# Two of eight half row blocks of a turn: ScalarE's sign of the value minus one for VectorE's clamp, in a two-layer graph kernel

## The chip, the cores and the metric

The kernel runs on one core of one Trainium2 chip. The metric is the device time of one execution in microseconds (us). Three executions of the kernel before took 1476.55, 1482.0 and 1483.78 us, a median of 1482.0 us.

## The reference

The input is `x` (8192 nodes by 64 features, float32) and `adj` (8192 x 8192, int32, 256 MB, whose values are 0 or 1), with a weight matrix, two attention vectors and a bias. Two layers run one after the other, and both read the same adjacency matrix:

```python
# layer 0: keep an edge where adj == 1
h = jnp.maximum(_layernorm(x), 0.0)
x = x + (matmul((adj == 1), h) + h)
# layer 1: keep an edge where adj > 0, softmax over the row
h = jnp.maximum(_layernorm(x), 0.0)
wh = h @ weight_w
e = leaky_relu((wh @ a_src)[:, None] + (wh @ a_dst)[None, :], 0.01)
attention = softmax(where(adj > 0, e, -1e9), axis=1)
x = x + (attention @ wh + bias)
```

So the kernel has to know of each value whether it is one, and whether it is above zero.

## The kernel before, in words

**Stages.** Layer 0 streams the whole matrix through the core once and, while it does, packs it into bits that stay on chip. Layer 1 then works from the bits alone. Layer 0 is 16 turns (`turns`, line 239) of four row blocks of 128 rows. A row block is two halves of 4096 columns, and a half is two quarters of 2048 columns. So a turn has eight halves, r = 0 to 7, and sixteen quarters of 1 MB. One quarter has 128 partitions of 2048 int32.

**A half's way.** SyncE loads its two quarters (line 385) into two of the four slots of `adj_in`: halves with an even r use slots 0 and 1, the others 2 and 3. VectorE's `clamp` (line 440) maps each quarter to fp8 values 0, 1 or 2 in `clamped_adj`, which has one buffer for even and one for odd halves. TensorE's `pack` (line 625) sums values times powers of four into words in PSUM, 32 matmuls of 16 columns. ScalarE's `evacuate` (line 767) copies the words to SBUF as 16-bit integers. VectorE's `unpack` (line 451) makes the fp8 masks of layer 0 and the bits kept for layer 1 out of them. TensorE's `multiply` (line 634, matmuls at 644) multiplies the masks by the features, 32 matmuls of 192 columns. After an odd half ScalarE's `copy_sum` (line 776) takes the sum out of PSUM, and GpSimd adds it to the row block (`add_sum`, line 952).

**Order.** The order is written out by hand, each engine's queue runs in order, and semaphores tie the engines together. At step r VectorE clamps half r+1 and then unpacks half r; TensorE packs half r+1 and then multiplies half r; ScalarE evacuates half r+1. SyncE loads a quarter as soon as the one that was in its slot four quarters before is clamped (line 384).

**Work of the turn before.** Between these steps a turn works on the rows that the turn before finished. VectorE: `centre` at r = 1, `scale` at r = 2, `take_wh` at r = 5 (its first instruction is line 510). ScalarE: `store_x1` at r = 0, `root` at r = 1 (line 791, with a load of its function table), `copy_turned` at 3, `copy_s` at 4, `take_exps` at 5. TensorE: `turn_h` at 3, `project` at 4. GpSimd: `base` at the start, `build` after its third row block.

**Pair turns.** Turns 5 to 12 also do a part of layer 1 ahead of time, as two pairs n = 0 and 1 each: ScalarE's `sign_pair` (line 820), in halves of eight instructions, at r = 0 and 1 for n = 0 and at 2 and 3 for n = 1; VectorE's `spread_pair` at 0 and 4 and `split_pair` (line 573) at 2 and 5; TensorE's `multiply_pair` (line 685) at 3 and 4, then 6 and 7; ScalarE's `copy_pair` (line 829) at 4 and 7; GpSimd's `add_pair` (lines 982, 986); ScalarE's `store_pair` at 6 and, for n = 1, at the very end of the turn. `scale` of a turn precedes `split_pair` of n = 0 on VectorE; `root` precedes the second half of the signs of n = 0 on ScalarE. The other turns are called plain here.

Of the kernel before, what the change touches and what calls it, by code (L numbers as in the profile page):

```python
# [4 lines left out]
F32 = mybir.dt.float32  # L5
# [13 lines left out]
def gnn_two_layers(  # L19
# [42 lines left out]
    DE = D + 1  # L62
    SUPW = SUP * P
    CT = 16
    NCH = T // CT
    NE = 8
    T0 = CT // SUP + 1
# [8 lines left out]
    def done(k):  # L76
        return k + HEAD

    ctx = ExitStack()
    with ctx:  # L80
        def sb(name, shape, dt):
            return ctx.enter_context(nc.sbuf_tensor(name, shape, dt))

        def sem(name):
            return ctx.enter_context(nc.semaphore(name))
# [11 lines left out]
        wh_mean = sb("wh_mean", [P, D], F32)  # L97
        bias_b = sb("bias_b", [P, D], F32)
        flag = sb("flag", [P, 1], I32)
        d_abs = sb("d_abs", [P, 2], F32)  # L100
        psum = ctx.enter_context(nc.psum_tensor("psum", [P, 8, 512], F32))
        x1_dram = nc.dram_tensor("x1_rows", [NS, P, SUP * D], F32, kind="Internal").ap()
# [87 lines left out]
        def wait_apart(eng, s, value):  # L190


            eng.wait_ge(s, value)
            eng.sem_inc(waited[eng.engine], 1)
# [22 lines left out]
        x_in = [sem("x_in0"), sem("x_in1")]  # L217
        adj_landed = [sem(f"adj_landed{k}") for k in range(4)]
        clamped, packed, evacuated = sem("clamped"), sem("packed"), sem("evacuated")
        unpacked, multiplied = sem("unpacked"), sem("multiplied")  # L220
        sum_copied, sum_added = sem("sum_copied"), sem("sum_added")
        consts_ready, v_chain, p_chain = sem("consts_ready"), sem("v_chain"), sem("p_chain")
# [35 lines left out]

        SIGN_AT, SPREAD_AT, SPLIT_AT = ((0, 1), (2, 3)), (0, 4), (2, 5)
        MULTIPLY_AT, COPY_AT, STORE_AT, ADD_AT = ((3, 4), (6, 7)), (4, 7), (6, 8), (2, 3)  # L260

        def first(turn):
            return isinstance(turn, int) and turn == 0

        def last_turn(turn):
            return isinstance(turn, int) and turn == TURNS - 1
# [101 lines left out]
        with nc.Block() as block:  # L368
            @block.sync
            def _(sp):  # L370
                for k in range(2):
                    sp.dma_start(x_all[:, k], x_rows[:, k * HALF:(k + 1) * HALF, :]).then_inc(x_in[k], 16)

                def body(turn, pairs=()):
                    if pairs:
                        sup, j = pairs[0]
                        sp.wait_ge(s_stored, pairs[-1][0] * 16 + 32)
                        sp.wait_ge(pair_signs, done(sup * 2 + j))
                    for n, (sup, j) in enumerate(pairs):
                        sp.dma_start(pair_s[:, n, :], s_pairs[sup, j].broadcast_to([P, 2 * P])  # L380
                                     ).then_inc(pair_s_in, 16)
                    for m in range(4 * NB):

                        sp.wait_ge(clamped, done(turn * (4 * NB) + m + 1 - 4))
                        sp.dma_start(adj_in[:, m % 4, :],
                                     adj_rows[turn * NB + m // 4, :, (m % 4) * QUART:(m % 4 + 1) * QUART]
                                     ).then_inc(adj_landed[m % 4], 16)
                turns(sp, body)

                for s in range(2):  # L390
                    sp.wait_ge(unpacked, done(2 * T - 2 + 2 * s))
                    load_s(sp, s, s)
                sp.wait_ge(x1_stored, 16 * NS)
                sp.wait_ge(wh_stored, 16 * NS + 16)
                sp.wait_ge(s_stored, 16 * NS + 16)

            @block.vector
            def _(dve):
# [127 lines left out]
                def body(turn, pairs=()):  # L526
                    if not isinstance(turn, int):
                        chain.n = turn * LINKS + (count[0] - LINKS)
                    elif turn:
                        chain.n = count[0] + (TURNS - 2) * LINKS  # L530
                    for r in range(2 * NB):
                        if r < 2 * NB - 1:
                            if not (first(turn) and r == 0):
                                clamp(turn, r + 1)
                        elif not last_turn(turn):
                            clamp(turn + 1, 0)
                        unpack(turn, r)
                        if first(turn):
                            if r < 2:
                                norm_early((3, 4)[r], 1)  # L540
                            if r == 3:
                                take_turned_weights()
                            if r == 6:
                                take_w_a()
                        elif r == 1:
                            centre(turn - 1)
                        elif r == 2:
                            scale(turn - 1)
                        elif r == 5:
                            take_wh(turn - 1)  # L550
                        for n, (sup, j) in enumerate(pairs):
                            if r == SPREAD_AT[n]:
                                spread_pair(sup, j)
                            if r == SPLIT_AT[n]:
                                split_pair(sup, j)
                    if first(turn):
                        count[0] = chain.n
# [62 lines left out]
            def _(pe):  # L620
# [3 lines left out]

                def pack(turn, r):
                    n = turn * (2 * NB) + r
                    pe.wait_ge(clamped, done(n * 2 + 2))
                    wait_apart(pe, evacuated, done(n + 1 - 2))
                    for t in range(HALF):
                        last = nc.tensor.matmul(psum[:, r % 2, t * W4:(t + 1) * W4],  # L630
                                                clamped_adj[:, r % 2, t, :], pack4[:, :], start=True, stop=True)
                    last.then_inc(packed, 1)
# [104 lines left out]

            @block.scalar
            def _(act):
                for s in (evacuated, sum_copied, dev_ready, h1_t_ready, s_copied, exp_ready, signs_ready, first_copied,  # L740
                          pair_signs, pair_copied):
                    act.sem_inc(s, HEAD)
                act.sem_inc(s_stored, 16)
# [23 lines left out]
                def evacuate(turn, r):  # L767
                    n = turn * (2 * NB) + r
                    act.wait_ge(packed, done(n + 1))


                    act.wait_ge(unpacked, done(n + 1 - 4))
                    nc.scalar.activation(words4[:, r % 4, :, :].rearrange("p t w -> p (t w)"),  # L773
                                         psum[:, r % 2, :], ACT.Copy).then_inc(evacuated, 1)

                def copy_sum(turn, r):
                    b = turn * NB + r // 2
# [59 lines left out]
                def body(turn, pairs=()):  # L837
                    sup = turn - 1
                    for r in range(2 * NB):
                        if r < 2 * NB - 1:  # L840
                            evacuate(turn, r + 1)
                        elif not last_turn(turn):
                            evacuate(turn + 1, 0)
                        pair_copies(pairs, r)
                        if first(turn) and r == 0:
                            for stage, k in ((2, 1), (3, 1)):
                                norm_early(stage, k)
                        if last_turn(turn) and r == 6:
                            signs(act, 0, 0, 2, 1)
                        if r % 2 == 1:  # L850
                            copy_sum(turn, r)
                        if r == 6 and not last_turn(turn):
                            act.wait_ge(base_built, turn + 1)
                            act.dma_start(x_sup, x_sups[turn + 1]).then_inc(x_landed, 16)
                        if first(turn):
                            continue
                        if r == 0:
                            store_x1(sup)
                        elif r == 1:
                            root(sup)  # L860
                        elif r == 3:
                            copy_turned(sup)
                        elif r == 4:
                            copy_s(sup)
                        elif r == 5:
                            take_exps(sup)
                        pair_steps(pairs, r)
                    pair_steps(pairs, 2 * NB)
# [13 lines left out]

                for stage, k in ((0, 0), (1, 0), (0, 1)):
                    norm_early(stage, k)
                evacuate(0, 0)
                for stage, k in ((2, 0), (1, 1), (3, 0)):
                    norm_early(stage, k)
# [15 lines left out]
            def _(pool):  # L903
# [3 lines left out]
                pool.sem_inc(g_built, HEAD)  # L907
                pool.sem_inc(pair_added, HEAD)

                link(nc.gpsimd.memset(pack4[:, :], 0.0))  # L910
                for k in range(4):
                    for e in range(2):
# [406 lines left out]
```

## Time and profile before

The profiled execution has a span of 1479.6 us from its first to its last instruction; no other time is given for it. The median of the three timed runs is 2.4 us above that.

| Engine | busy, us | share of the span |
|---|---|---|
| TensorE (PE) | 1270.8 | 86% |
| VectorE (DVE) | 1213.6 | 82% |
| ScalarE (ACT) | 857.4 | 58% |
| GpSimd (POOL) | 345.7 | 23% |

Layer 0 takes the first 820 us or so and layer 1 the rest. In layer 0 the 256 loads of 1 MB keep the DMA engines at 92 to 98% over stretches of 100 us; in layer 1 they are at 6% and TensorE is at 97%.

How to read the views: a row of the timeline begins with its start in us from the span's start and its duration in us; then come the engine, the line of the kernel, the operation, output and input, a count (x32 means that 32 alike in a row are merged), and in square brackets the engine's idle time just before it and what ended that. A row of the windows gives a stretch, its length, the busy time of each engine with the number of instructions, the granted TensorE clock as a share of full speed, the busy share of the DMA engines, and GB/s. A row of groups gives line, engine, operation, names, shapes and count, then the busy time in us and the mean duration of one in ns, then idle time before them.

### The profile page before, as it was taken

What the parts mean: (1) busy time and instruction counts of PE and PEld (TensorE: products, weight loads), DVE (VectorE), ACT (ScalarE), POOL (GpSimd) and SP (SyncE); (2) the same over time, 40 slices, a digit from 0 to 9 for tenths busy, and PEclk for the clock granted to TensorE, in tenths of its full rate; (3) what the DMA queues carried; (4) which work ended last, traced back from release to release, by engine and by line L of the source; (5) the groups of instructions that cost most, each with busy time, mean ns of one, the idle gap of its engine ahead of it and who ended that gap; (6) DMA issues with size and microseconds to landing.
All of it is one profiled execution on the core that took longest, in us unless ns stands there. A gap on an engine that the chain in (4) does not pass through costs nothing. (4 is left out here: it accounts for less than half of the span.)

```text
span 1479.6 us, 43884 instructions
## 1 busy us (share of the span) xinstructions
PE 1270.8 (86%) x16613; PEld 1223.8 (83%) x16613; DVE 1213.6 (82%) x2504; ACT 857.4 (58%) x1519; POOL 345.7 (23%) x485
## 2 busy tenths in 40 slices
PE   0677887898789779879787798999999999999997
PEld 0676777788779678778677798999999999998997
DVE  7989989989999999999899777778787766676664
ACT  3222222434534543543222688999989999898992
POOL 3223442343453353154325220000000000000000
PEclk9889889799999999899988999999999999999999
DMA  7799999998899899999999201000110000000000
GB/s 253 288 374 397 385 376 361 350 343 318 318 351 327 321 338 341 312 330 350 356 375 379 81 5 52 23 21 21 25 33 16 9 9 16 16 16 16 2 9 9
DMA packets 77458, 293.07 MB, mean 198 GB/s; under 512 B 31264, under 2 KB 41504, under 8 KB 44592
## 3 DMA queue, kind: packets, MB, share of 16 engines
q1 hardware_dynamic: 55456, 283.17, 52.1%
q10 hardware_dynamic: 21904, 8.51, 2.2%
q8 instruction: 72, 1.18, 0.3%
q14 instruction: 26, 0.21, 0.0%
HBM read 283.20 MB, written 8.45 MB: 197 GB/s over the span
## 5 line engine op out<-in xcount | busy, mean ns | idle before, releaser
L360 PE MATMUL psum<-gparts,arena 128*128 128x195 bf16 x7168 | 619.0, 248 | 15.3 <-issue 12.4
L360 PEld LDWEIGHTS psum<-gparts,arena 128*128 128x128 fp8e4 x7168 | 616.4, 98 | 17.7 <-issue 16.8
L309 ACT ACTIVATE arena<-arena,d_col 128x512 int8<-128x512 f32 x896 | 554.3, 709 | 53.0 <-DVE arena L341 50.0
L644 PE MATMUL psum<-arena 128*128 128x192 bf16 x4096 | 416.2, 268 | 57.3 <-DVE arena L464 50.6
L644 PEld LDWEIGHTS psum<-arena 128*128 128x128 fp8e4 x4096 | 382.2, 107 | 70.7 <-issue 62.9
L446 DVE TENSOR_SCALAR arena<-arena 128x2048 fp8e4<-128x2048 int32 x256 | 327.0, 1311 | 27.0 <-DMA arena<-adj 17.8
L773 ACT ACTIVATE arena<-psum 128x512 uint16<-128x512 f32 x128 | 75.8, 593 | 281.8 <-PE psum L630 197.7
L630 PEld LDWEIGHTS psum<-pack,arena 128*128 128x128 fp8e4 x4096 | 116.1, 96 | 132.2 <-issue 130.8
L630 PE MATMUL psum<-pack,arena 128*128 128x16 bf16 x4096 | 122.0, 170 | 119.3 <-DVE arena L446 119.2
L317 DVE TENSOR_SCALAR arena<-words 128x512 uint16 (+1 forms) x448 | 97.7, 291 | 112.7 <-PE psum L360 108.2
L341 DVE TENSOR_TENSOR arena<-arena 128x2048 uint16<-128x2048 uint16 x112 | 140.7, 1256 | 35.6 <-ACT arena L309 28.7
L344 DVE TENSOR_TENSOR arena<-arena 128x2048 uint16<-128x2048 uint16 x112 | 141.3, 1262 | 3.8
L464 DVE TENSOR_SCALAR arena<-arena 128x512 uint16<-128x512 uint16 x512 | 144.1, 341 | 0.0
L1299 POOL TENSOR_TENSOR arena<-arena,bias_b 128x256 f32<-128x256 f32 x16 | 18.8, 1175 | 522.4 <-DMA arena<-x_rows 494.6
L781 ACT ACTIVATE arena<-psum 128x192 f32<-128x192 f32 x64 | 21.2, 331 | 153.3 <-PE psum L644 153.3
L955 POOL TENSOR_TENSOR arena<-arena 128x64 f32<-128x64 f32 x64 | 29.5, 461 | 321.1 <-ACT arena L781 316.3
L685 PE MATMUL psum<-gparts,words 128*128 128x195 bf16 x1024 | 93.8, 248 | 4.0 <-DVE words L575 4.0
L685 PEld LDWEIGHTS psum<-gparts,words 128*128 128x128 fp8e4 x1024 | 88.8, 98 | 5.0 <-issue 4.8
L948 POOL TENSOR_TENSOR arena<-arena 128x256 f32<-128x256 f32 x48 | 53.3, 1111 | 131.4 <-DMA x_rows<-arena 73.8
L459 DVE SCALAR_TENSOR_TENSOR arena<-arena 128x256 uint32<-128x256 uint32 x128 | 71.3, 557 | 1.0 <-ACT arena L773 0.9
L473 DVE SCALAR_TENSOR_TENSOR words<-arena 128x128 uint32 (+1 forms) x128 | 43.8, 343 | 16.7
L820 ACT ACTIVATE words<-gparts,d_col 128x256 int8<-128x256 f32 x128 | 52.7, 493 | 3.8 <-issue 2.6
(108 smaller groups left out, 776.6 us busy)
## 6 DMA issues: line engine op xcount, KB each, us to landing
arena<-adj SPq DMA_DIRECT2D x256, 1024.0 KB, 7.9
arena<-s_row SPq DMA_DIRECT2D x16, 256.0 KB, 3.4
partial_sums<-gparts ACTq DMA_DIRECT2D x16, 130.0 KB, 5.4
arena<-partial_sums SPq DMA_DIRECT2D x8, 260.0 KB, 2.8
arena<-x ACTq DMA_DIRECT2D x16, 128.0 KB, 13.0
x_rows<-arena ACTq DMA_DIRECT2D x16, 128.0 KB, 5.2
wh_rows<-arena ACTq DMA_DIRECT2D x16, 128.0 KB, 10.8
gparts<-s_row SPq DMA_DIRECT2D x16, 128.0 KB, 4.2
```

The lines of the kernel that those rows point to most:

```text
L309: last = nc.scalar.activation(sign[:, h % 2, k, :], s_rows[:, par, :], ACT.Sign, bias=d_col[:, t:t + 1])
L317: last = nc.vector.tensor_scalar(e16[m], w16, by, 0x4040, op, ALU.bitwise_and)
L341: nc.vector.tensor_tensor(l16, e16, g16, ALU.bitwise_and).then_inc(low_ready, 1)
L344: nc.vector.tensor_tensor(e16, e16, l16, ALU.bitwise_xor).then_inc(masks_ready, 1)
L360: last = nc.tensor.matmul(psum[:, 4 * par + b, g * 3 * DE:(g + 1) * 3 * DE], m[:, slot, (h % 2) * HC + k, b * P:(b + 1) * P].bitcast(FP8), ...
L446: nc.vector.tensor_scalar(clamped_adj[:, r % 2, q * HALF // 2:(q + 1) * HALF // 2, :].rearrange("p t i -> p (t i)"), adj_in[:, 2 * (r % 2) ...
L459: nc.vector.scalar_tensor_tensor(out=any4.rearrange("p t w -> p (t w)"), in0=w32, scalar=1, in1=w32, op0=ALU.logical_shift_right, op1=ALU. ...
L464: last = nc.vector.tensor_scalar(m16[:, :, k, :], words4[:, r % 4, :, :], 6 - 2 * k, 0x4040, ALU.logical_shift_left, ALU.bitwise_and)
L630: last = nc.tensor.matmul(psum[:, r % 2, t * W4:(t + 1) * W4], clamped_adj[:, r % 2, t, :], pack4[:, :], start=True, stop=True)
L644: last = nc.tensor.matmul(psum[:, bank, 0:3 * D], m8[:, t, :], h_parts[:, tt, :, :].rearrange("p c d -> p (c d)"), start=(tt == 0), stop=( ...
L685: last = nc.tensor.matmul(psum[:, 2 + b, g * 3 * DE:(g + 1) * 3 * DE], m[:, t, b * P:(b + 1) * P].bitcast(FP8), gparts[:, t, g, :, :].rear ...
L773: nc.scalar.activation(words4[:, r % 4, :, :].rearrange("p t w -> p (t w)"), psum[:, r % 2, :], ACT.Copy).then_inc(evacuated, 1)
```

## The change

Halves 2 and 6 of each turn are no longer clamped by VectorE. ScalarE computes the sign of the value minus one: -1, 0 or 1 where the clamp gives 0, 1 or 2. The missing one is put back on the packed words: their copy adds 0x5555 as its bias. The halves done by ScalarE count on a semaphore of their own, `compared`; SyncE's loads and TensorE's `pack` wait for whichever of the two applies. ScalarE issues the compare of half r+2 at step r, behind the evacuation of half r+1, `copy_pair` and `copy_sum`, and ahead of `store_x1`, `copy_s` and the pair signs.

```diff
+        COMPARED = (2, 6)
+        CLAMPED = tuple(r for r in range(2 * NB) if r not in COMPARED)
+        def reduced(turn, r):
+            kinds, s = (COMPARED, compared) if r in COMPARED else (CLAMPED, clamped)
+            return s, turn * (2 * len(kinds)) + 2 * kinds.index(r)
...
-                        sp.wait_ge(clamped, done(turn * (4 * NB) + m + 1 - 4))
+                        if m < 4:
+                            s, n = reduced(turn - 1, m // 2 + 2 * NB - 2)
+                        else:
+                            s, n = reduced(turn, m // 2 - 2)
+                        sp.wait_ge(s, done(n + m % 2 + 1))
...
-                            if not (first(turn) and r == 0):
+                            if not (first(turn) and r == 0) and r + 1 not in COMPARED:
                                 clamp(turn, r + 1)
...
-                    pe.wait_ge(clamped, done(n * 2 + 2))
+                    s, k = reduced(turn, r)
+                    pe.wait_ge(s, done(k + 2))
...
-                                         psum[:, r % 2, :], ACT.Copy).then_inc(evacuated, 1)
+                                         psum[:, r % 2, :], ACT.Copy, bias=float(ONES if r in COMPARED else 0)
+                                         ).then_inc(evacuated, 1)
+                def compare(turn, r):
+                    n = turn * (2 * NB) + r
+                    act.wait_ge(packed, done(n + 1 - 2))
+                    for q in range(2):
+                        wait_apart(act, adj_landed[2 * (r % 2) + q], (turn * NB + (r // 2 + 1)) * 16)
+                        nc.scalar.activation(
+                            clamped_adj[:, r % 2, q * HALF // 2:(q + 1) * HALF // 2, :].rearrange("p t i -> p (t i)"),
+                            adj_in[:, 2 * (r % 2) + q, :], ACT.Sign, bias=minus_one[:, :], saturate=False
+                            ).then_inc(compared, 1)
...
                         if r % 2 == 1:
                             copy_sum(turn, r)
+                        if r + 2 in COMPARED:
+                            compare(turn, r + 2)
...
+                act.wait_ge(consts_ready, 1)
                 evacuate(0, 0)
...
+                nc.gpsimd.memset(minus_one[:, :], -1.0)
```

## Rows read from the trace of the kernel before

**Rows 1.** Windows: two stretches of 100 us, two of 20, plain and pair turns

```profile
core 0: us, PE busy (x) PEld busy (x) DVE busy (x) ACT busy (x) POOL busy (x), PEclk, DMA share, GB/s
100.00:200.00 100.00, 78.94 (x1157) 72.68 (x1155) 92.17 (x201) 24.24 (x42) 38.82 (x56) 0.89 0.98 377
500.00:600.00 100.00, 86.55 (x1259) 81.87 (x1257) 92.84 (x204) 44.47 (x98) 37.82 (x54) 0.95 0.93 331
...
120.00:140.00 20.00, 13.85 (x245) 13.02 (x246) 18.61 (x39) 5.50 (x10) 12.03 (x17) 1.00 1.03 414
...
620.00:640.00 20.00, 19.36 (x305) 18.14 (x303) 18.87 (x40) 6.58 (x15) 8.63 (x12) 1.00 1.00 363
```

**Rows 2.** Timeline, VectorE: first instruction of `centre`, turns 1, 5, 13 and 15

```profile
93.70 0.42 DVE L489 TENSOR_REDUCE arena<-arena 128x4 f32<-128x256 f32 x1
...
276.19 0.42 DVE L489 TENSOR_REDUCE arena<-arena 128x4 f32<-128x256 f32 x1
...
705.98 0.42 DVE L489 TENSOR_REDUCE arena<-arena 128x4 f32<-128x256 f32 x1
...
796.12 0.42 DVE L489 TENSOR_REDUCE arena<-arena 128x4 f32<-128x256 f32 x1
```

**Rows 3.** Groups of instructions on ScalarE, that bear on the compare's duration

```profile
L763 ACT ACTIVATE arena<-gparts 128x2048 bf16<-128x2048 f32 x2 | 3.8, 1910 | 7.0 <-DVE gparts L430 7.0
...
L309 ACT ACTIVATE arena<-arena,d_col 128x512 int8<-128x512 f32 x896 | 554.3, 709 | 53.0 <-DVE arena L341 50.0 <-POOL arena L958 2.9
...
L820 ACT ACTIVATE words<-gparts,d_col 128x256 int8<-128x256 f32 x128 | 52.7, 493 | 3.8 <-issue 2.6 <-POOL arena L958 1.3
```

**Rows 4.** Timeline, a pair turn from step 0 to step 3, all engines

```profile
432.17 4.45 PE L644 MATMUL psum<-arena 128*128 128x192 bf16 x32 [0.84 <-DVE arena L464]
...
434.46 2.35 DVE L446 TENSOR_SCALAR arena<-arena 128x2048 fp8e4<-128x2048 int32 x2
434.92 0.60 ACT L773 ACTIVATE arena<-psum 128x512 uint16<-128x512 f32 x1 [5.71 <-POOL gparts L986]
...
435.88 3.31 ACT L820 ACTIVATE words<-gparts,d_col 128x256 int8<-128x256 f32 x8 [0.36 <-issue]
...
436.95 0.94 PE L630 MATMUL psum<-pack,arena 128*128 128x16 bf16 x32 [0.33 <-DVE arena L446]
...
441.02 0.33 ACT L781 ACTIVATE arena<-psum 128x192 f32<-128x192 f32 x1 [1.36 <-PE psum L644]
441.37 1.28 ACT L791 ACT_TABLE_LOAD   x1
...
442.77 3.28 ACT L820 ACTIVATE words<-gparts,d_col 128x256 int8<-128x256 f32 x8
...
443.66 0.89 DVE L459 SCALAR_TENSOR_TENSOR arena<-arena 128x256 uint32<-128x256 uint32 x1
...
445.75 4.79 PE L644 MATMUL psum<-arena 128*128 128x192 bf16 x32 [0.86 <-DVE arena L464]
...
447.62 1.22 DVE L573 TENSOR_TENSOR words<-words 128x2048 uint16<-128x2048 uint16 x1
...
450.37 2.91 PE L685 MATMUL psum<-gparts,words 128*128 128x195 bf16 x32
```

**Rows 5.** Timeline, the pair turn before that one, steps 4 and 5

```profile
407.55 0.58 ACT L773 ACTIVATE arena<-psum 128x512 uint16<-128x512 f32 x1
...
408.03 0.80 ACT L829 ACTIVATE gparts<-psum 128x780 f32<-128x780 f32 x1
...
411.85 0.96 PE L630 MATMUL psum<-pack,arena 128*128 128x16 bf16 x32
...
415.57 0.33 ACT L781 ACTIVATE arena<-psum 128x192 f32<-128x192 f32 x1 [1.77 <-PE psum L644]
```

**Rows 6.** Timeline, plain turns: `take_wh`, and the evacuation of half 1

```profile
162.42 0.42 DVE L510 COPY arena<-psum 128x256 f32<-128x256 f32 x1 [0.79 <-PE psum L663]
...
179.27 0.60 ACT L773 ACTIVATE arena<-psum 128x512 uint16<-128x512 f32 x1
```

More of the change, by code:

```diff
@@ L64, in gnn_two_layers @@
     CT = 16
+    ONES = 0x5555
     NCH = T // CT
@@ L99, in gnn_two_layers @@
         flag = sb("flag", [P, 1], I32)
+        minus_one = sb("minus_one", [P, 1], F32)
         d_abs = sb("d_abs", [P, 2], F32)
@@ L219, in gnn_two_layers @@
         clamped, packed, evacuated = sem("clamped"), sem("packed"), sem("evacuated")
+        compared = sem("compared")
         unpacked, multiplied = sem("unpacked"), sem("multiplied")
@@ L739, in _ @@
             def _(act):
-                for s in (evacuated, sum_copied, dev_ready, h1_t_ready, s_copied, exp_ready, signs_ready, first_copied,
+                for s in (evacuated, compared, sum_copied, dev_ready, h1_t_ready, s_copied, exp_ready, signs_ready, first_copied,
                           pair_signs, pair_copied):
```

## The prediction, made before the changed kernel was run

> **What bounds the kernel now.** I read the windows first, to see which part of layer 0 hangs on what. The change touches layer 0 alone. There VectorE is busy 92 to 93% of the time in both kinds of turn, while DMA moves 377 GB/s in plain turns and 331 in pair turns [rows 1]. Then the starts of `centre`, one in a turn, for the length of a turn [rows 2]: from turn 1 to turn 5 (276.19 - 93.70) / 4 = 45.6 us for a plain turn; from 5 to 13 (705.98 - 276.19) / 8 = 53.7 for a pair turn; from 13 to 15 (796.12 - 705.98) / 2 = 45.1 for a plain one again. 16.8 MB in 45.3 us is 370 GB/s for the matrix alone; the best short stretch moved 414 GB/s, which would be 40.5 us, and one of a pair turn 363 at a DMA share of 1.00, 46.2 us [rows 1]. So plain turns are held by VectorE and, close behind, by DMA; pair turns have some 7 us of room to DMA and hang on the engines.
>
> Last I read the timeline of one pair turn, to see what the relief of VectorE would meet. The turn begins badly for ScalarE: the evacuation of half 1 starts at 434.92, after 5.71 us in which ScalarE waited for GpSimd's pair sum [rows 4] (it is behind `store_pair` at the end of the turn before). VectorE was clamping half 2 just then. Next on ScalarE come the signs of the first pair in two parts, 3.31 and 3.28 us, with a sum, a table load and a root between. They end at 446.05; the split that needs them starts at 447.62, so only 1.5 us of slack is left there. The pair's matmuls follow at 450.37.
>
> **The change, part by part.**
>
> *Removed:* four clamps a turn. A pair of them takes 2.35 us [rows 4], so VectorE gets back 2.35 us at r = 1 and again at r = 5, 4.7 us a turn. Alone, that would be 8 x 4.7 = 38 us over the pair turns.
>
> *Added on ScalarE:* four instructions of 128x2048 a turn. The trace has that size with a constant bias: 1910 ns. With a bias out of a tile it has 493 ns at 256 columns and 709 at 512 [rows 3]: 0.84 ns a column, so 709 + 1536 x 0.84 = 2.0 us at 2048. Between 1.9 and 2.0 I take 3.9 us for a pair of them. That is 1.5 us longer than VectorE's pair, and ScalarE has room for 7.8 us a turn on the average (44 of 100 us busy [rows 1]). What decides is what stands behind it in ScalarE's queue.
>
> *A pair turn, half 2.* Behind the compare are `store_x1`, the first pair signs, and only then the evacuation of half 2. On the times of rows 4: evacuation 434.92 to 435.5; compare to 439.4; signs (the 0.36 us of issue before them is hidden now) to 442.7; evacuation of half 2, 0.57 long, to 443.2. VectorE starts to unpack half 2 at 443.3, against 443.66 before. So of the 2.35 us saved at r = 1, 2.0 are lost in a new wait at once. TensorE packs half 2 at 439.55 instead of 436.95: 2.6 us in which it stands idle. It then multiplies half 1 from 440.7, 2.8 us at full clock, to 443.5. `copy_sum` at 443.6, and, by the 1.75 us between 441.02 and 442.77, the second signs start at 445.4 and end at 448.7. The split moves from 447.62 to 448.8, and the pair's matmuls, after the split's two instructions of 1.22, to 451.3: 1.0 us later than 450.37. If the multiplication of half 1 runs at the lower clock, as those at 432.17 and 445.75 do with 4.45 and 4.79 us after idle TensorE [rows 4], it is 2.65 us later. Both ends stay in the range: +1.0 to +2.7; I take +1.5: the two slow ones in the rows followed idle time as the multiplication of half 1 will, but the one at 436.95 and after it did not, and I don't know how the 2.6 us will count.
>
> *The same turn, half 6.* From the pair's matmuls (one turn before 450.37, so at 397.1) to the pack of half 6 at 411.85 [rows 4, 5] are 14.8 us, and in the timeline TensorE runs through them without a gap, so it passes that delay on, and VectorE's gain at r = 5 is spent waiting for `project` in `take_wh`. The compare comes behind `copy_pair`: evacuation 407.55, copy 408.03 to 408.83, compare to 412.7, pack at 412.9 instead of 411.85 [rows 5]: +1.0, in 0 to +1.5. `multiply` and `copy_sum` (415.57) follow by the same amount.
>
> *Why this comes back every turn.* From `copy_sum` at 415.57 [rows 5] to the next turn's evacuation at 434.92 [rows 4], 19.35 us, runs GpSimd's work: sums, `build`, pair sum. Nothing shortens it. So evacuation, compare, signs, split, pair, `project`, compare, `copy_sum`, GpSimd, evacuation is a ring, and its length is the turn: +1.5 + 1.0 = +2.5 us, bounds +1 to +4.2. Eight pair turns: +20 us, in +8 to +34.
>
> *Plain turns.* No signs. The evacuation of half 1 is at 179.27 to 179.87 [rows 6]; compare to 183.8, pack to 184.8, evacuation to 185.5, before VectorE has clamped half 3, so no wait there. The root is later through the chain pack, multiply, `copy_sum`, table load (1.28 us [rows 4]), and leaves about 0.8 of the 2.35 us; without a table load ahead of the evacuation up to 2.35. The second clamp gives nothing: VectorE already waited 0.79 us for `project` before `take_wh` [rows 6], and waits longer. DMA sets the other bound: 45.3 us against 40.5 at the best rate. I take -1.0 us a turn, in 0 to -2.4; seven turns (1 to 4, 13 to 15): -7 us, in 0 to -17. Turn 0 waits for the matrix, and I count it at nothing.
>
> *The rest.* The later `store_x1` delays `base`, hidden in the time in which GpSimd waits for its next sum (it is busy 38 of 100 us [rows 1]). Slots 0 and 1 come free some 1 to 3 us later, in pair turns covered by DMA's room. The bias in the copy, one memset and the changed waits cost nothing that a row shows; the range covers them.
>
> *Sum:* 1479.6 + 20 - 7 = 1492.6 us of span; with the 2.4 us between span and median 1495.
>
> *A rule against it.* In the rows a sign follows the root's table load (441.37, 1.28 us) with no load of its own [rows 4], and the pair signs of step 0 follow the exponentials' table in the same way. The Trainium skill, "ScalarE: Activation LUTs", "Table sets: the hidden batching unit", says that a load is placed before an activation whose function is not in the active set, and "What ACT_TABLE_LOAD costs" puts a switch at some 2.66 us, drain included. By that page's price two switches for every compare would add 5.3 us to each; the trace has the load alone, and no gap behind it.
>
> **The rivals.**
>
> *The relief counts (24%).* ScalarE's chain is not the last to end, because the evacuation of half 1 moves forward or TensorE's order gives way; VectorE then sets the pair turn and each clamp counts. For it: VectorE at 92 to 93% and ScalarE at 44% [rows 1]. Against: the 5.71 us of waiting before 434.92, and 1.5 us of slack ahead of the split [rows 4]. One of two clamps in eight pair turns is -19, both are -38; with -7 to -12 in the plain turns 1432 to 1456. It decides once the evacuation of half 1 starts over 3 us sooner than 434.92.
>
> *They cancel (21%).* The pair turn gets +1 (TensorE at full clock, half 6 hidden), the plain turn -1 to -1.5: 8 - 9 = about 0, 1481 to 1483.
>
> *A table load per compare (5%).* Sign needs a set of its own in plain turns. By the row's 1.28 us, two loads for each of two compares are 5.1 us a turn on ScalarE, in 16 turns up to 82; half of it on the path, with the +13: 1535.
>
> *That the change doesn't do what it says:* the sign takes the DMA'd int32 as the clamp does, and the packing gets the same amount of data; I give it nothing.
>
> **How the numbers follow.** Forecast 50%, 1495 us, its own range 1482 + 8 - 17 = 1473 to 1482 + 34 = 1516. The range of 8 in 10 reaches a little toward the relief: 1465 to 1512. Below it lies most of the relief (15%), above it the table loads. A measurement can tell about 0.5%, 7 us. Slower by more (above 1489.4): the forecast's upper part and the table loads, 53%; within: 23%; faster: 24%.
>
> **What would show it.** In the changed trace: a compare pair near 3.9 us; the pair turn, between starts of `centre`, at 55 to 57 us, the plain turn at 43.5 to 45; new idle of VectorE before its unpacking with the evacuation as the releaser, and of TensorE before pack with ScalarE as the releaser, about 2.6 and 1 us in a pair turn; the evacuation of half 1 still ended by GpSimd. I am wrong if the pair turn is shorter than 53.7 us, if the evacuation of half 1 no longer waits for GpSimd, or if DMA waits take the place of ScalarE's.

## The result: 1518.5 us, slower by 2.65%, and the profile after

The changed kernel took 1518.49 us (median of four runs, 1514.35 to 1525.05) against 1480.68 us for the kernel before (four runs). The ratio is 1.0265 with a 95% interval of 1.0239 to 1.029. The direction was forecast, the size was not: 1495 us had been predicted, and 1512 was the upper end of the range. Where one execution fell into a slower state at a lower granted clock (of all those used here, one of the five of `half0`, 1503.41 us), it is left out.

The profiled execution has a span of 1513.7 us (1515.47 us as timed). First the windows, as in [rows 1]; then the starts of `centre`, as in [rows 2], for turns 5, 8, 9 and 13.

```profile
100.00:200.00 100.00, 77.01 (x1126) 70.85 (x1125) 79.98 (x188) 38.52 (x49) 34.61 (x54) 0.88 0.99 378
500.00:600.00 100.00, 81.08 (x1085) 76.34 (x1086) 74.86 (x186) 59.09 (x106) 25.62 (x42) 0.86 0.81 296
...
271.55 0.42 DVE L504 TENSOR_REDUCE arena<-arena 128x4 f32<-128x256 f32 x1
...
447.58 0.42 DVE L504 TENSOR_REDUCE arena<-arena 128x4 f32<-128x256 f32 x1
...
505.60 0.42 DVE L504 TENSOR_REDUCE arena<-arena 128x4 f32<-128x256 f32 x1
...
737.52 0.42 DVE L504 TENSOR_REDUCE arena<-arena 128x4 f32<-128x256 f32 x1
```

VectorE's busy share in pair turns falls from 92.8 to 74.9%, and the time does not fall with it: DMA moves 296 GB/s instead of 331, since its slots come free no faster, and TensorE's granted clock falls from 0.95 to 0.86. No engine is now busy for even 82% of a pair turn; what sets it is a series of waits. Where the 34.1 us of span went, from the starts of `centre` in both traces:

| stretch | before, us | after, us | difference |
|---|---|---|---|
| start, to turn 1 | 93.7 | 91.3 | -2.4 |
| turns 1 to 4, plain | 182.5 | 180.2 | -2.3 |
| turns 5 to 12, pair | 429.8 | 466.0 | +36.2 |
| turns 13 and 14, plain | 90.1 | 89.1 | -1.0 |
| turn 15 | 36.3 | 38.8 | +2.5 |
| the rest | 647.2 | 648.3 | +1.1 |

The pair turn went from 53.7 to 58.2 us, and from turn 7 on five are 58.0 us and the last 57.9. The compare's own row, beside [rows 3], is in the groups of instructions of the kernel after:

```profile
L799 ACT ACTIVATE arena<-arena,minus_one 128x2048 fp8e4<-128x2048 int32 x64 | 124.6, 1993 | 2.2 <-DMA arena<-adj 2.1
```

It took 1993 ns (2.0 us had been extrapolated), and a pair of them 3.89 us. The Trainium skill, "ScalarE: Activation LUTs", "What ACT_TABLE_LOAD costs", gives about 1990 ns for this size with a bias from a tile; the trace agrees.

The timeline of one pair turn after the change answers to [rows 4]. Set its evacuation at 560.99 beside the one at 434.92 before: 126.07 us apart.

```profile
560.99 0.60 ACT L789 ACTIVATE arena<-psum 128x512 uint16<-128x512 f32 x1 [5.91 <-POOL gparts L1018]
561.49 1.99 ACT L799 ACTIVATE arena<-arena,minus_one 128x2048 fp8e4<-128x2048 int32 x1
...
563.38 1.99 ACT L799 ACTIVATE arena<-arena,minus_one 128x2048 fp8e4<-128x2048 int32 x1
...
565.27 3.29 ACT L848 ACTIVATE words<-gparts,d_col 128x256 int8<-128x256 f32 x8
565.51 1.00 PE L646 MATMUL psum<-pack,arena 128*128 128x16 bf16 x32 [2.82 <-ACT arena L799]
...
566.37 5.28 PE L660 MATMUL psum<-arena 128*128 128x192 bf16 x32
...
571.76 0.33 ACT L809 ACTIVATE arena<-psum 128x192 f32<-128x192 f32 x1 [2.72 <-PE psum L660]
...
573.51 3.28 ACT L848 ACTIVATE words<-gparts,d_col 128x256 int8<-128x256 f32 x8
...
576.83 1.23 DVE L588 TENSOR_TENSOR words<-words 128x2048 uint16<-128x2048 uint16 x1 [1.69 <-ACT words L848]
...
579.46 4.18 PE L701 MATMUL psum<-gparts,words 128*128 128x195 bf16 x32 [4.34 <-DVE words L590]
```

The compare is where the prediction had put it, and the pack of half 2 is 2.5 us late (565.51 against 436.95 + 126.07 = 563.02). Then TensorE multiplies half 1 in 5.28 us instead of 2.80. `copy_sum` waits for it and is 4.7 us late; the root and the second signs follow; the split is 3.1 us late and, for the first time, waits for the signs. The pair's matmuls start 3.0 us late and take 4.18 us instead of 2.91: 4.3 us late at their end. The windows over exactly these stretches show why, with the multiplication of half 7 of the turn before, after no gap, as the third row (columns as in [rows 1]):

```profile
566.37:571.65 5.28, 5.28 (x45) 4.99 (x42) 4.58 (x9) 2.67 (x7) 1.61 (x2) 0.50 1.01 363
579.46:583.64 4.18, 4.18 (x39) 3.98 (x40) 4.04 (x10) 1.01 (x3) 0.00 (x0) 0.67 0.48 151
551.84:554.64 2.80, 2.80 (x32) 2.57 (x32) 2.11 (x4) 1.31 (x2) 2.53 (x4) 1.00 1.01 424
```

A granted clock of 0.50 is the lower of TensorE's two levels, 1.2 GHz, all through the multiplication of half 1, after 2.82 us of idle and a short pack; over the pair's matmuls, after 4.34 us of idle, it is 0.67, a part at either level.

A wait alone doesn't decide it. TensorE also waits 0.85 us for the compare of half 6, in every pair turn; in turns 7 to 12 the multiplication behind it takes 2.80 us all the same (4.45 and 4.34 in turns 5 and 6). In turn 9:

```profile
538.50 0.94 PE L646 MATMUL psum<-pack,arena 128*128 128x16 bf16 x32 [0.85 <-ACT arena L799]
...
539.30 2.80 PE L660 MATMUL psum<-arena 128*128 128x192 bf16 x32
```

### The profile page after: what moved, and what is told of

Its sections match the earlier page's. It is cut to its first block and busy times, and to the rows that moved or that the text cites. A ratio compares the mean times of both kernels' runs of the same rounds, so it can differ in the third digit from the quotient of the medians.

```text
span 1513.7 us, 43882 instructions
## 1 busy us (share of the span) xinstructions
PE 1282.8 (85%) x16613; PEld 1237.3 (82%) x16613; DVE 1134.5 (75%) x2440; ACT 975.6 (64%) x1583; POOL 323.7 (21%) x486
## 5 line engine op out<-in xcount | busy, mean ns | idle before, releaser
L320 ACT ACTIVATE arena<-arena,d_col 128x512 int8<-128x512 f32 x896 | 554.4, 710 | 53.4 <-DVE arena L352 49.7
L660 PE MATMUL psum<-arena 128*128 128x192 bf16 x4096 | 421.6, 270 | 35.1 <-DVE arena L479 32.5
L660 PEld LDWEIGHTS psum<-arena 128*128 128x128 fp8e4 x4096 | 386.1, 108 | 46.3 <-issue 37.7
L461 DVE TENSOR_SCALAR arena<-arena 128x2048 fp8e4<-128x2048 int32 x192 | 252.9, 1350 | 30.5 <-DMA arena<-adj 21.1
L701 PE MATMUL psum<-gparts,words 128*128 128x195 bf16 x1024 | 104.8, 265 | 34.8 <-DVE words L590 34.8
L701 PEld LDWEIGHTS psum<-gparts,words 128*128 128x128 fp8e4 x1024 | 97.3, 105 | 38.4 <-issue 36.3
L799 ACT ACTIVATE arena<-arena,minus_one 128x2048 fp8e4<-128x2048 int32 x64 | 124.6, 1993 | 2.2 <-DMA arena<-adj 2.1
L474 DVE SCALAR_TENSOR_TENSOR arena<-arena 128x256 uint32<-128x256 uint32 x128 | 66.1, 516 | 34.6 <-ACT arena L789 34.2
L980 POOL TENSOR_TENSOR arena<-arena 128x256 f32<-128x256 f32 x48 | 44.5, 926 | 114.0 <-DMA x_rows<-arena 54.1
```

The source lines that it names most:

```text
L320: last = nc.scalar.activation(sign[:, h % 2, k, :], s_rows[:, par, :], ACT.Sign, bias=d_col[:, t:t + 1])
L461: nc.vector.tensor_scalar(clamped_adj[:, r % 2, q * HALF // 2:(q + 1) * HALF // 2, :].rearrange("p t i -> p (t i)"), adj_in[:, 2 * (r % 2) ...
L660: last = nc.tensor.matmul(psum[:, bank, 0:3 * D], m8[:, t, :], h_parts[:, tt, :, :].rearrange("p c d -> p (c d)"), start=(tt == 0), stop=( ...
L701: last = nc.tensor.matmul(psum[:, 2 + b, g * 3 * DE:(g + 1) * 3 * DE], m[:, t, b * P:(b + 1) * P].bitcast(FP8), gparts[:, t, g, :, :].rear ...
L799: nc.scalar.activation(clamped_adj[:, r % 2, q * HALF // 2:(q + 1) * HALF // 2, :].rearrange("p t i -> p (t i)"), adj_in[:, 2 * (r % 2) + ...
```

## The experiments

**Which of the two halves costs it.** Two kernels, each with one half given back to VectorE. The "ring theory" of the expectations is the prediction's chain of waits that comes back every turn.

```diff
-        COMPARED = (2, 6)
+        COMPARED = (2,)      # half2
+        COMPARED = (6,)      # half6
```

> Only half 2 goes to ScalarE, half 6 stays with VectorE. Ring theory (the compare of half 2 stands ahead of the pair signs in ScalarE's queue, the split waits for the signs, and TensorE falls to its lower clock in the gaps that this opens): nearly the whole loss stays; the pair turn is 57.0 to 57.5 us (58.0 with both halves, less the 0.85 us for which TensorE waited for the compare of half 6), about 1505 to 1512 us in all. Rival (slots 0 and 1 of the input are freed late, so loads come late, and each of the two compares carries half of it): pair turn 55.6, about 1500 us.

> Only half 6 goes to ScalarE, half 2 stays with VectorE. Ring theory: the signs of a pair and the split are where they were before the change, TensorE packs half 6 some 0.85 us late, and that fits into the 1.2 to 1.5 us of slack in front of the unpacking of half 1 and of the split; the pair turn stays at 53.3 us within 0.7, 1474 to 1486 us in all. Rival (late slots, half of the loss for each compare): pair turn 55.6 us, about 1500 us.

`half2` took 1506.08 us (ratio 1.0178, 1.0161 to 1.0195), as the ring theory had it. Its pair turns are 57.4 to 58.2 us, not 57.0 to 57.5: taking half 6 away gains next to nothing in them (2.9 us in all eight; the profiled executions differ by 8.4 us, the rest of it spread over the plain turns, the start and layer 1). `half6` took 1495.31 us (1.011, 1.0065 to 1.0156), a miss of that theory by 9 us, and nearer the rival's 1500. Four of its pair turns are 54.3 to 54.6 us, the other four 55.2 to 57.9, and its last two plain turns 46.4 instead of 45. The timeline of TensorE at its pack of half 6 shows what had been left out:

```profile
526.17 0.98 PE L646 MATMUL psum<-pack,arena 128*128 128x16 bf16 x32 [0.86 <-ACT arena L799]
...
527.01 4.18 PE L660 MATMUL psum<-arena 128*128 128x192 bf16 x32
```

The wait of 0.86 us is what had been worked out, and it would have fitted into the slack. But the multiplication behind it took 4.18 us instead of 2.80. The two effects together are 2.2 us, more than the slack. The wait is 0.85 or 0.86 us in all eight pair turns, the slow multiplication comes in six of them. From one evacuation of half 1 to the next it is 55.3, 53.2, 55.6, 53.3 and 55.7 us from turn 7 on, and the two short stretches are those in which the multiplication behind this wait took 2.80 us. It is slower by 1.2 to 1.5 us in the others; where the rest of the 2.4 us comes from was not followed. So the lower clock is a part of what half 6 costs alone. The rival (late slots) fails: from 330 to 700 us no engine waits for a load of the matrix, neither in the kernel before nor in the changed one, `half2` or `half6`, and in `half2` one of the two compares makes nearly the whole of the pair turn's loss.

**The clock.** Matmuls that nobody reads, put where TensorE was idle.

```diff
+                def fill(sup, count):
+                    pe.wait_ge(pair_copied, done(2 * sup))
+                    flat = h_parts.rearrange("p t c d -> p (t c d)")
+                    for _ in range(count):
+                        nc.tensor.matmul(psum[:, 2, 0:192], flat[:, 0:128], flat[:, 192:384], start=True, stop=True)
...
+                        if pairs and r == 3:
+                            fill(pairs[0][0], 40)
                         pair_products(pairs, r)
+                        if pairs and r == 1:
+                            fill(pairs[0][0], 28)
```

> The changed kernel with matmuls that nobody reads in two places of a pair turn: 28 of 128x192 ahead of the pack of half 2, 40 ahead of the first pair's matmuls, where TensorE waited 2.82 and 4.34 us. If the lower clock after those gaps is a part of the loss, the multiplication of half 1 goes from 5.28 us to about 2.8 to 3.2, the pair's first matmuls from 4.18 to 2.9, and the pair turn from 58.0 to 54.5 to 56 us, 1495 to 1505 us in all. If the clock does not follow what TensorE does just before, or the gaps alone make the loss, the pair turn stays at 58.0 us or grows by the matmuls added, 1518 us or more.

It took 1499.5 us (1.0125, 1.0105 to 1.0144): 19 us less than the changed kernel with 544 matmuls more. The trace is a better witness than the total, since the filling worked in some turns and not in others. From the start of `centre` to the next it is 54.2 us in turns 7 and 8, and 57.8 to 58.0 in turns 10 to 12. First the multiplication of half 1 of turn 8 in TensorE's timeline, then the same of turn 11 (line 697 is the filling; of the 28 in turn 8 the row shows the last 21):

```profile
440.84 1.90 PE L697 MATMUL psum<-arena 128*128 128x192 bf16 x21
443.32 0.94 PE L646 MATMUL psum<-pack,arena 128*128 128x16 bf16 x32 [0.59 <-ACT arena L810]
444.12 2.80 PE L660 MATMUL psum<-arena 128*128 128x192 bf16 x32
...
603.90 2.47 PE L697 MATMUL psum<-arena 128*128 128x192 bf16 x28
611.01 1.00 PE L646 MATMUL psum<-pack,arena 128*128 128x16 bf16 x32 [4.64 <-ACT arena L810]
611.87 5.19 PE L660 MATMUL psum<-arena 128*128 128x192 bf16 x32
```

In turn 8 the filling reached to within 0.6 us of the pack, and the multiplication took 2.80 us; in turn 11 it ended 4.64 us ahead, and the multiplication took 5.19. The compare, the signs and their order are the same in both, but TensorE came to the filling earlier in turn 11, where the multiplication of half 0 had run in 2.80 us and not in 4.38. That of half 5 differs too, 4.04 us in turn 11 against 2.80 in turn 8. These two make 3.6 of the 3.8 us between the turns; and turn 9, where only that of half 5 is slow (3.97 us), is 55.5 us long. So of the 4.6 us by which the changed kernel's pair turns of 58.0 us are longer than those before (53.4 in the mean of turns 7 to 12), the clock makes about 3.8 (58.0 against 54.2), and the longer series by itself about 0.8. It fits with the changed kernel's own rows, where the two slow stretches are 2.5 and 1.3 us longer than at full clock.

**The relief without the price.** ScalarE's compare covers 64 columns only, so halves 2 and 6 are mostly left out of the computation.

```diff
-                            clamped_adj[:, r % 2, q * HALF // 2:(q + 1) * HALF // 2, :].rearrange("p t i -> p (t i)"),
-                            adj_in[:, 2 * (r % 2) + q, :], ACT.Sign, bias=minus_one[:, :], saturate=False
+                            clamped_adj[:, r % 2, q * HALF // 2, 0:64],
+                            adj_in[:, 2 * (r % 2) + q, 0:64], ACT.Sign, bias=minus_one[:, :], saturate=False
```

> Both halves are off VectorE, and ScalarE's compare covers only 64 of its 2048 columns, so most of halves 2 and 6 is not computed; the waits, the order and all other work stay. It shows what the relief of VectorE is worth if ScalarE's part costs next to nothing. Ring theory: the signs and TensorE's order are as before, so VectorE's 4.7 us can't all count; the pair turn is 51 to 52.5 us and the plain turn 42.5 to 44 (DMA), 1450 to 1465 us in all. Rival 1 (VectorE alone sets the pair turn): 48.6 us and about 1430 us. Rival 2 (TensorE sets it and the relief is worth nothing): 53.3 us, about 1475 us.

It took 1462.21 us (0.9879, 0.9855 to 0.9902). Its pair turns are 52.5 to 53.4 us and its plain turns 43.2 to 45.1. So even almost free of charge, two clamps less, 4.7 us of VectorE's time, are worth 0.9 us of a pair turn (52.8 in the mean against 53.7) and 1.6 of a plain one (43.9 against 45.4). The 51 to 52.5 us expected for the pair turn was somewhat low. The rival by which VectorE alone sets the pair turn is out, and with it what a reading of busy shares would have promised. But the ring is whole in `short`: ScalarE's evacuation of half 1 still waits for GpSimd, and from `copy_sum` of half 5 to it are 19.3 us, as in the kernel before. So this is the relief's worth with the ring in place.

```profile
474.05 0.60 ACT L789 ACTIVATE arena<-psum 128x512 uint16<-128x512 f32 x1 [5.71 <-POOL gparts L1018]
```

**The ring through GpSimd.** In both kernels ScalarE waits nearly 6 us at the end of a pair turn for GpSimd's pair sum, only because it issues its store. Here GpSimd issues it.

```diff
                         if r == STORE_AT[n]:
-                            store_pair(sup, j)
...
                                             ).then_inc(pair_added, 1)
+                    wait_apart(pool, pair_added, done(u + 1))
+                    pool.dma_start(partial_dram[sup][:, j * 4 * DE:(j + 1) * 4 * DE],
+                                   pair_sums.rearrange("p n d -> p (n d)")).then_inc(pair_stored, 16)
```

(The first count of `pair_stored` comes from a small transfer at the start instead of ScalarE's increment.)

> The kernel before, but GpSimd itself issues the store of its pair sums, so ScalarE no longer waits for them at the end of a pair turn (and one small transfer more at the start). Ring theory: in the kernel before, VectorE sets the pair turn and the evacuation of half 1 has slack, so nothing much changes: pair turn 52.5 to 53.5 us, 1470 to 1482 us in all. Rival (the wait for GpSimd is itself what holds the pair turn): it shortens by up to 3.4 us a turn, about 1455 us.

> The changed kernel with the same move of the store to GpSimd. Ring theory: the ring of evacuation, compare, signs, split, pair, sum and GpSimd is cut; the evacuation of half 1 starts some 3 us earlier, the compare and the signs with it, and the gaps in front of the pack of half 2 and of the pair's matmuls shrink, so that the pair turn falls from 58.0 us to 52.5 to 55, 1470 to 1495 us in all. Rival (compare and signs in series are too long by themselves, wherever the evacuation starts): 57 to 58 us, above 1508 us.

On the kernel before it changed little, but not for the better: 1483.49 us (1.004, 1.0016 to 1.0064), its pair turns at 54.4 us, 0.7 us longer and above the 52.5 to 53.5 expected. On the changed kernel it took 49 us away: 1469.24 us (0.9945 of the kernel before, 0.9926 to 0.9965), a little below the range expected, the pair turns at 51.9 to 52.9 us after a first one of 53.8. The timeline of a pair turn of that kernel:

```profile
525.40 0.60 ACT L789 ACTIVATE arena<-psum 128x512 uint16<-128x512 f32 x1 [0.45 <-PE psum L647]
525.89 3.88 ACT L799 ACTIVATE arena<-arena,minus_one 128x2048 fp8e4<-128x2048 int32 x2
...
529.92 0.94 PE L647 MATMUL psum<-pack,arena 128*128 128x16 bf16 x32 [1.98 <-ACT arena L799]
530.46 3.30 ACT L848 ACTIVATE words<-gparts,d_col 128x256 int8<-128x256 f32 x8 [0.68 <-issue]
530.72 2.80 PE L661 MATMUL psum<-arena 128*128 128x192 bf16 x32
...
543.25 2.91 PE L702 MATMUL psum<-gparts,words 128*128 128x195 bf16 x32 [0.41 <-DVE words L591]
```

The evacuation no longer waits for GpSimd but only for its pack. The compare still holds TensorE up, for 1.98 us now; the multiplication runs in 2.80 (4.45 in two of the eight pair turns), and ahead of the pair's matmuls 0.41 us are left of 4.34. The rival (compare and signs in series are too long wherever they start) is out. The same two compares cost 38 us with the ring, and without it gain 8 against the kernel before and 14 against `before_store`, which has the same store on GpSimd. That is the strongest evidence for the ring. It doesn't separate the ring from the clock, as the shorter gaps took most of the slow multiplications away with them. Why `before_store` is slower than the kernel before was not tested.

**Another place for the compare.** Half 0 of the next turn at step 6, where ScalarE has no signs behind it.

```diff
-        COMPARED = (2, 6)
+        COMPARED = (0,)
...
-                        elif not last_turn(turn):
-                            clamp(turn + 1, 0)
...
-                        if r + 2 in COMPARED:
-                            compare(turn, r + 2)
+                        if r == 6 and not last_turn(turn):
+                            compare(turn + 1, 0)
...
+                compare(0, 0)
                 evacuate(0, 0)
```

> Half 0 of the next turn in place of halves 2 and 6, compared on ScalarE at step 6, where ScalarE waited over 5 us for a pack in the kernel before, with no pair signs behind it. VectorE is relieved of one clamp of 2.9 us a turn, and nothing of the ring becomes longer. Ring theory: TensorE packs half 0 on time, and the pair turn is bound by the old ring with its 1.2 to 1.5 us of slack: 51.8 to 52.8 us, the plain turn 43.5 to 45, 1460 to 1472 us in all. Rival (anything of 3.9 us on ScalarE delays its successors, wherever it is): pair turn 54 us or more, 1485 us or more.

> Half 0 on ScalarE at step 6, and the store of the pair sums issued by GpSimd: relief and cut ring together. Ring theory: the pair turn is VectorE's again, 53.3 less 2.9, 50.3 to 51.5 us, 1450 to 1462 us in all, below both kernels. Rival (TensorE's order or DMA sets the next bound at once): the same as with the store on ScalarE, 1460 to 1472 us.

`half0` took 1475.12 us (0.9981, 0.9947 to 1.0015): no difference, and 3 us above the 1460 to 1472 expected. Half of its pair turns are 51.3 to 53.3 us, about as forecast, but the others are 53.6 to 60.7. The profile's waits name three stretches, of 4.1, 5.9 and 9.7 us, in which GpSimd waited for the store of the pair sum before it could overwrite it, and ScalarE then for GpSimd; they lie in the turns of 54.2, 56.9 and 60.7 us. No other kernel with the store on ScalarE has such a wait; why the store was late was not followed. `half0_store` took 1461.88 us (0.9892, 0.9868 to 0.9915), at the upper end of what was expected and below both kernels, though its pair turns are 51.5 to 53.2 us rather than 50.3 to 51.5.

**Relief where it fits.** Two more with the store on GpSimd: half 2 alone at its place, and halves 0 and 2.

> Half 2 alone on ScalarE with the store of the pair sums issued by GpSimd. Half 2 alone cost nearly as much as both halves while the ring was whole (1506 against 1518 us); with the ring cut its relief should count. Ring theory: 52 to 53 us a pair turn, 1465 to 1475 us in all, as with both halves (1469), since the relief at half 6 is spent waiting for the projection. If half 6 on ScalarE helps after all once the ring is cut: 1475 us or more.

> Halves 0 and 2 on ScalarE with the store issued by GpSimd: the two places where each has helped with the ring cut (1462 us for half 0 alone). If VectorE still sets the pair turn, a second relief of 2.35 us brings it to 50 to 51.5 us, 1445 to 1457 us in all. If TensorE's order and its lower clock after gaps set it: 52 to 53 us, 1458 to 1468 us, no better than half 0 alone.

`half2_store` took 1467.54 us (0.9923, 0.9894 to 0.9953), the same as `after_store` within the noise: half 6 on ScalarE gives nothing. `half02_store` took 1444.84 us (0.9798, 0.9756 to 0.984), at the lower end of the 1445 to 1457 expected, 34 us below the kernel before and 74 below the changed one, with pair turns of 49.6 to 50.5 us (the first 54.0) and turns 13 and 14, plain ones, of 42.5 and 41.5. Its pair turns are 50.6 us in the mean against 54.4 in `before_store`: with the ring cut, 3.8 of some 5.2 us of clamping taken off VectorE come back. In a stretch of its pair turns:

```profile
500.00:600.00 100.00, 87.65 (x1302) 83.38 (x1300) 92.39 (x208) 63.51 (x114) 40.42 (x64) 0.95 0.94 353
```

VectorE is back at 92%, TensorE's clock at 0.95, and DMA at 353 GB/s: here the moved work gained time, and VectorE and TensorE are as busy as they were before it.

## Why the prediction was wrong

**What held of the mechanism in a pair turn.** The wait of ScalarE for GpSimd, the compare ahead of the signs, TensorE's wait before the pack of half 2 (2.6 us forecast, 2.82 measured), the split's wait for the signs, `take_wh` waiting for the projection (1.93 us), and the ring that repeats it each turn all stand in the trace, and with the ring cut the loss was gone.

**The step that failed: the size of the term for half 2.** It was +1.5 us, between +1.0 at full clock and +2.7 with the multiplication of half 1 at the lower clock. At the start of the pair's matmuls it was +3.0, at their end +4.3. Two things were mis-sized. The slow multiplication took 5.28 us, at a granted clock of 0.50 all through, where 4.45 of [rows 4] had been taken, a stretch whose granted clock was 0.62. And the consequence was followed for one operation only: the late split opens a second gap of 4.34 us, after which the pair's matmuls took 1.27 us longer. I had called the lower clock one end of a range and taken a value near the other. In the kernel before, the two slow multiplications of [rows 4] each came behind a pack for which TensorE had waited, 1.62 and 2.98 us, and the fast one of half 1 behind a pack that had waited 0.33 us. The new gap was forecast at 2.6 us, so the rows of this turn spoke for the slow case (the last line below is the window over the multiplication at 432.17, columns as in [rows 1]):

```profile
430.39 0.94 PE L630 MATMUL psum<-pack,arena 128*128 128x16 bf16 x32 [1.62 <-DVE arena L446]
...
438.10 2.80 PE L644 MATMUL psum<-arena 128*128 128x192 bf16 x32 [0.20 <-DVE arena L464]
...
443.88 1.00 PE L630 MATMUL psum<-pack,arena 128*128 128x16 bf16 x32 [2.98 <-DVE arena L446]
...
432.17:436.62 4.45, 4.45 (x32) 4.05 (x32) 4.31 (x12) 1.34 (x3) 1.40 (x3) 0.62 0.96 337
```

The change also takes one slow multiplication away: that of half 2, 4.79 us before, runs in 2.80 at 572.31, with no gap ahead of its pack. The slow stretch moved ahead of `copy_sum` and the signs, where the split waits for it.

**Half 6: the size was right, its place in the sum was not.** TensorE's wait was 0.85 us (1.0 forecast), but it did not add: `half2`, without it, has turns of nearly the same length. From `copy_sum` of half 5 to the next evacuation it is 19.3 us in `half2` and 18.8 in the changed kernel, so most of the delay came back on GpSimd's part of the ring, which had been called fixed. Alone, in `half6`, the same compare does cost about 1 us, in part at least through the clock.

**Pair turns in all.** +2.5 us a turn, with +4.2 as the upper bound, against +4.5 measured: 20 us forecast, 36.2 measured.

**Plain turns.** -1.0 us was taken, -0.55 measured ((2.3 + 1.0) / 6), inside the bounds. In `short` it was 1.6 us, so the full compare gives back about 1 us here too; its path wasn't followed. Turn 15 was counted with the plain ones and lost 2.5 us, so that the seven gave 0.8 us where 7 had been forecast; the start gained 2.4.

**The rivals.** "The relief counts" named the point from which it decides: the evacuation of half 1 over 3 us sooner. That is what moving the store did, and the kernel then was faster than before, though by 8 us and not 25 or more: in `after_store`, too, the relief is worth less than the clamps. No table load was added, so that rival fell. The one by which they cancel needed the full clock.

**The range.** Its upper end left out the case in which the multiplication of half 1 and the pair's matmuls are both slow, which was the case in every pair turn. From turn 8 on the waits repeat within 0.05 us, so the turns do not average over it.

## What to carry to other kernels

Before work is moved to an engine with idle time, follow that engine's queue from the new work to the next thing that others wait for, and look at what delays the queue's start; an engine's mean busy share (44% here) says nothing of it. If the new wait falls on TensorE, work the turn out with the matmuls behind it, and behind every gap that follows from it, at the lower clock as well, and let the range reach that case; here it came true for two of the three gaps in every pair turn. A wait at the end of a turn that seems covered (moving the store changed the kernel before by only 0.4%) can be what decides the next change: here cutting it first and then moving the work gave the fastest kernel.

## What the runs showed of the hardware that was not expected

- After 2.82 us of idle and a pack of 1.0 us, the granted clock was 0.50 for the whole 5.28 us of the next 32 matmuls; after a mere 0.86 us of idle in `half6` the next 32 took 4.18 us instead of 2.80. But the same wait was followed by 2.80 us in two of `half6`'s eight pair turns and in six of the changed kernel's, so its length alone does not decide. In the kernel before, the pack of half 2 after 0.33 us of idle was followed by 2.80.
- The filling kept the clock where it ended 0.5 to 0.8 us before the pack (turns 7 to 9), and did not where it ended 4.64 us before (turns 10 to 12).
- A DMA issued by GpSimd keeps GpSimd busy: the issue of the store took 834 ns in the mean in `half0_store` and 1200 in `before_store`. VectorE's `unpack` instructions of 128x512 took 397 ns in `half0_store` between 500 and 600 us, against 350 in the kernel before, but 362 in `before_store`, where the issue is longest of the two; so the issue does not explain that, and its cause is open.
